# Picking x through 64-column matmul pairs in one PSUM bank, and one more picked step

## The edit

Before, a tile was picked by two full-width matmuls (high and mid part, 128 columns, one for each stream, each into a PSUM bank of its own) and by two of 64 columns (the low part, the halves of the array for the two streams); all low parts of a step's tiles came first and then the full-width ones. A picked step's first layer contracted over 128 rows, which added the parts. Now each of the three parts is a 64-column matmul for each stream, stream 0 into partitions 0 to 63 and stream 1 into 64 to 127 of one bank, where the three parts add up; a tile's six matmuls stand together. ScalarE copies 512 columns of it in place of 1024, into the buffer that the early gathered steps use, and the first layer of a picked step is that of the early steps, over 64 rows for each stream. The freed bank serves the table's building in the prologue. 29 steps are picked in place of 28.

```diff
--- before.py
+++ after.py
@@ -48,7 +48,7 @@
     AS = 4
     NOH = 14
     AHEAD = 5
-    PICKED = 28
+    PICKED = 29
     REST = 8
     NX = 12
     NXB = 8
@@ -204,7 +204,6 @@
         xg = best[:, GE:3 * GE].rearrange("p (u e) -> p u e", u=2)
         onehot = best[0:SR, 3 * GE:5 * GE].bitcast(bf16).rearrange("p (u h e) -> p u h e", u=2, h=2)
         pick = best[:, 5 * GE:5 * GE + 2 * TG * 2 * SL].rearrange("p (u n s) -> p u n s", u=2, s=SL)
-        xp = best[:, 7 * GE:9 * GE].rearrange("p (h e) -> p h e", h=2)
         a_st = oh[:, :, :].rearrange("p n e -> p (n e)")[:, 0:2 * AS * TG * NPC * HID]\
             .rearrange("p (s t h w c) -> p s t h w c", s=AS, t=TG, h=2, w=NPC)
 
@@ -235,19 +234,20 @@
         ps_h = pb("ps_h", [HID, 2, GE])
         ps_mr = pb("ps_mr", [P, GE])
         ps_acc = pb("ps_acc", [P, GE])
-        ps_g = pb("ps_g", [P, 2, GE])
+        ps_g = pb("ps_g", [P, GE])
+        ps_t = pb("ps_t", [P, GE])
         ps_k = pb("ps_k", [P, GE])
 
         acc_v = ps_acc[0:ROWS, 0:WB * C1].rearrange("p (w c) -> p w c", c=C1)
         slots_ps = ps_acc[:, GE - SL:GE]
         slots_v = slots_ps.rearrange("p (a n) -> p a n", a=1).to_broadcast([P, TG * 2, SL])
         ps_xt = [ps_x, ps_k]
-        ps_a = [ps_x, ps_mr, ps_k, ps_g[:, 1, :]]
+        ps_a = [ps_x, ps_mr, ps_k, ps_t]
         ps_order = ps_acc[0:1, 0:1]
         node_keys_ps = ps_k[0:PN, :].bitcast(bf16)
-        ps_sum = ps_g[:, 0, 0:1]
-        ps_var = ps_g[:, 0, 1:2]
-        ps_bias = ps_g[:, 0, 2:3]
+        ps_sum = ps_g[:, 0:1]
+        ps_var = ps_g[:, 1:2]
+        ps_bias = ps_g[:, 2:3]
         ps_slot = ps_mr[0:SR, 0:1]
         ps_tail = ps_mr[0:ROWS, 0:WB + 1]
         last_keys_ps = ps_acc[:, 0:TG * NW]
@@ -697,7 +697,7 @@
 
                 def take_picked(k):
                     act.wait_ge(segment_ps, picked.index(k) + 1)
-                    act.activation(xp, ps_g[:, :, :], ACT.Copy).then_inc(x_sb, 1)
+                    act.activation(xg[:, k % 2, :], ps_g[:, :], ACT.Copy).then_inc(x_sb, 1)
 
                 def take_rows(j):
                     act.wait_ge(turn_ps, j + 1)
@@ -1161,31 +1161,18 @@
             pe.wait_ge(flag_ready, 1)
             windowed = pe.value_load(in_order[0:1, 0:1], min_val=0, max_val=1)
             with pe.If(windowed == 1):
-                def wide(n):
-                    t = n % TN
-                    for h in range(2):
-                        last = pe.matmul(ps_g[:, h, :], xtab[0:PN, t, 0:2, :].rearrange("p w c -> p (w c)"),
-                                         oh[0:PN, n % NOH, h * GE:(h + 1) * GE], start=t == 0, stop=t == TN - 1)
-                    if t == TN - 1:
-                        last.then_inc(segment_ps, 1)
-
-                def narrow(n):
-                    for h in range(2):
-                        pe.matmul(ps_g[h * C:(h + 1) * C, h, :], xtab[0:PN, n % TN, 2, :],
-                                  oh[0:PN, n % NOH, h * GE:(h + 1) * GE], start=False, stop=False)
-
                 def select(n, upto):
-                    if n < upto and n % TN == 0:
-                        parts = (wide, narrow)
-                    else:
-                        parts = (narrow, wide)
                     for m in range(n, upto):
+                        t = m % TN
                         if m < TN and (m % TG == 0 or m == n):
                             pe.wait_ge(x_lo, m // TG + 1)
                         pe.wait_ge(oh_ready, m + 1)
-                        parts[0](m)
-                    for m in range(n, upto):
-                        parts[1](m)
+                        for w in range(NPC):
+                            for h in range(2):
+                                last = pe.matmul(ps_g[h * C:(h + 1) * C, :], xtab[0:PN, t, w, :], oh[0:PN, m % NOH, h * GE:(h + 1) * GE],
+                                                 start=(t == 0 and w == 0), stop=(t == TN - 1 and w == NPC - 1))
+                        if t == TN - 1:
+                            last.then_inc(segment_ps, 1)
 
                 def last_piece(m, i, h):
                     pe.wait_ge(last_r_ready, h + 1)
@@ -1239,11 +1226,8 @@
 
                 def hidden_src(k):
                     for h in range(2):
-                        if k in picked:
-                            last = pe.matmul(ps_h[:, h, :], w_xs[:, :], xp[:, h, :], start=False, stop=True)
-                        else:
-                            last = pe.matmul(ps_h[:, h, :], w_xs[h * C:(h + 1) * C, :], xg[h * C:(h + 1) * C, k % 2, :],
-                                             start=False, stop=True)
+                        last = pe.matmul(ps_h[:, h, :], w_xs[h * C:(h + 1) * C, :], xg[h * C:(h + 1) * C, k % 2, :],
+                                         start=False, stop=True)
                     last.then_inc(hid_ps, 1)
 
                 def sums_of(j):
```

## What the kernel has to compute

```python
mean = jnp.mean(x, axis=0)
var = jnp.mean(jnp.square(x - mean), axis=0)
xn = (x - mean) * jax.lax.rsqrt(var + BN_EPS) * gamma + beta
xi = xn[dst]
xj = xn[src]
feat = jnp.concatenate([xi, xj - xi], axis=-1)
h = jax.nn.relu(feat @ W1 + b1)          # W1: 128 x 128
msg = h @ W2 + b2                        # W2: 128 x 64
agg = jax.ops.segment_max(msg, dst, num_segments=N_NODES)
agg = jnp.where(jnp.isfinite(agg), agg, 0.0)
# the result:
x = _layernorm(x + jax.nn.relu(agg), axis=-1)
```

## The kernel as it stood

| what | before |
|---|---|
| median of 3 runs | 1714.04 us |
| profiled execution: its own time | 1715.18 us |
| profiled execution: span | 1713.2 us |
| TensorE matmul busy | 1632.5 us (95%) |
| TensorE weight load busy | 876.6 us (51%) |
| VectorE busy | 1292.6 us (75%) |
| ScalarE busy | 872.0 us (51%) |
| GpSimd busy | 1286.0 us (75%) |
| mean granted clock | 0.972 |

### One profiled run, no edit

One profiled execution on the slowest core, in us unless ns is written; L12 is line 12 of the kernel. 1 busy time (PEld: TensorE's weight loads), 2 busy tenths in 40 slices (PEclk: granted clock), 3 DMA queues, 4 the chain that ended last, 5 costly groups with the idle time before them and its releaser, 6 DMA issues.

```text
span 1713.2 us, 31981 instructions
## 1 busy us (share of the span) xinstructions
PE 1632.5 (95%) x12305; PEld 876.6 (51%) x12305; DVE 1292.6 (75%) x2070; ACT 872.0 (51%) x968; POOL 1286.0 (75%) x1356
## 2 busy tenths in 40 slices
PE   4579999999999999999999999999999999999994
PEld 3334555555555555555555555555555555555553
DVE  5558787787877877878778778778787787877853
ACT  4455555455455454555455455555455445555552
POOL 7777777777777777777777777777777777777775
PEclk8579999999999999999999999999999999999996
DMA  7744444454444444434444444444444544444341
GB/s 177 224 131 118 104 117 119 117 126 106 118 111 127 112 118 119 125 100 123 112 126 118 105 127 124 113 117 106 127 118 101 129 110 124 124 104 125 96 99 26
DMA packets 132833, 202.32 MB, mean 118 GB/s; under 512 B 74828, under 2 KB 76937, under 8 KB 132648
## 3 DMA queue, kind: packets, MB, share of 16 engines
q0 software_dynamic: 43440, 85.03, 24.1%
q1 hardware_dynamic: 87946, 115.04, 21.4%
q10 hardware_dynamic: 1294, 0.20, 0.1%
HBM read 189.19 MB, written 12.60 MB: 118 GB/s over the span
## 4 chain that ended last, share of the span: by engine, by line
PE 91%; ACT 3%; DVE 2%; SPq 2%; DMA 1%; issue 1%; ACTq 1%; POOLq 0%; DVEq 0%
PE ps_g L1167 35%; PE ps_g L1174 17%; PE ps_mr L1211 11%; PE ps_h L1226 8%; PE ps_mr L1217 5%; PE ps_acc L1255 5%; PE ps_h L1236 5%; PE ps_h L1243 3%; DMA a_dram<-oh 1%; DMA src_t<-in_src 1%; PE ps_h L1245 1%; ACT hid L709 0%; DVE runmax L1014 0%; ACT best L665 0%; ACT best L661 0%
## 5 line engine op out<-in xcount | busy, mean ns | idle before, releaser
L532 POOL DMA_INDIRECT xb<-b_dram,src_ix x1248 | 1182.3, 947 | 380.4 <-issue 339.0
L940 DVE TENSOR_SCALAR oh<-ps_k 128x1024 bf16<-128x1024 bf16 x1372 | 849.7, 678 | 1.0
L1167 PE MATMUL ps_g<-oh,xtab 128*128 128x512 bf16 x2744 | 625.6, 380 | 0.0
L1167 PEld LDWEIGHTS ps_g<-oh,xtab 128*128 128x128 bf16 x2744 | 252.8, 98 | 348.2 <-issue 66.4
L704 ACT ACTIVATE best<-ps_mr 128x512 f32<-128x512 f32 x196 | 116.9, 596 | 536.0 <-PE ps_mr L1217 536.0
L1174 PE MATMUL ps_g<-oh,xtab 128*64 128x512 bf16 x2744 | 329.6, 379 | 0.8 <-DVE oh L940 0.8
L993 DVE TENSOR_TENSOR best<-ps_acc,last_key 128x336 f32<-128x336 f32 x196 | 99.0, 505 | 267.4 <-PE ps_mr L1217 267.4
L709 ACT ACTIVATE hid<-ps_h,bias 128x1024 f32<-128x1024 f32 x196 | 218.2, 1113 | 161.5 <-PE ps_h L1236 106.6
L1014 DVE TENSOR_TENSOR_SCAN runmax<-rb,runmax,ps_mr 128x512 f32<-128x512 bf16 x196 | 249.9, 1275 | 65.4 <-PE ps_mr L1211 63.8
L1211 PE MATMUL ps_mr<-hid,w 128*64 128x512 f32 x784 | 215.0, 627 | 17.9 <-ACT best L704 16.7
L665 ACT ACTIVATE best<-best,ones 126x1024 bf16<-126x1024 bf16 x196 | 225.2, 1149 | 6.4
(11 more groups left out here) (181 smaller groups left out, 537.3 us busy)
## 6 DMA issues: line engine op xcount, KB each, us to landing
kb<-keys_dram SPq DMA_DIRECT2D x98, 504.0 KB
rb<-reset_dram SPq DMA_DIRECT2D x98, 256.0 KB
xb<-b_dram,src_ix POOLq DMA_INDIRECT x1248
src_t<-in_src SPq DMA_DIRECT2D x56, 256.0 KB
aw<-a_dram SPq DMA_DIRECT2D x196, 31.5 KB
a_dram<-oh SPq DMA_DIRECT2D x6, 672.0 KB, 3.6
xwin<-xp_dram SPq DMA_DIRECT2D x196, 10.5 KB
out<-y SPq DMA_DIRECT2D x182, 10.5 KB
```

Of the source, the lines that this page charges most:

```text
L532: pool.indirect_dma_start(xb[:, u, t, h, :], None, b_dram[:, :], bass.IndirectOffsetOnAxis(ap=src_ix[:, b, q + t, h:h + 1], axis=0))\
L940: dve.tensor_scalar(oh[0:PN, n % NOH, :], node_keys_ps, n % TN + 0.5, None, ALU.is_equal).then_inc(oh_ready, 1)
L1167: last = pe.matmul(ps_g[:, h, :], xtab[0:PN, t, 0:2, :].rearrange("p w c -> p (w c)"), oh[0:PN, n % NOH, h * GE:(h + 1) * GE], start=t == ...
```

## Measured

The kernel now needs 0.82% more time.

The changed kernel takes 1728.49 us (median of 8 runs, 1725.22 to 1732.0) against 1714.44 us (median of 8, 1712.74 to 1716.83): ratio 1.0082, 95% interval 1.0069 to 1.0095. It is 14 us slower; 1729 us was forecast.

A forecast was written before the change was run, and what follows sets the result against it. TensorE was taken to bound the kernel: 1714 us plus 4 for picking, less 18 for the first layer, plus 31.4 for the 29th step, about 1731, taken as 1729 us; range 1714 to 1738.

The forecast's parts named there:

- TensorE sets the time: Whole kernel: TensorE's own work is 91% of the chain of waits, busy 95% of the span; only its work is counted.
- Three 64-column pairs cost what two full-width matmuls and a pair did: Picking, a step of 7 tiles: three pairs per tile take 4.48 us, about 4.67 us in all in place of 4.65.
- Pairs in one bank might lose their overlap: Picking: named as a risk on the slower side, for pairs that write one bank; no separate size or chance.
- Leaving the pairs costs a little more than before, 4 us over all steps: End of each step's picks: about 0.13 us as today, perhaps 0.05 more ahead of the transposes; some 4 us over 190 steps.
- The early form of the first layer saves 0.65 us in 28 steps, 18 us: Picked steps' first layer: matmuls 1.13 us in place of 1.88, less 0.1 for the switch of row form.
- The 29th step costs 31.4 us: Added picked step: 49 tiles of 0.64 us; its first layer costs about what the transposes it replaces did.
- The 8 gathers fewer buy nothing if TensorE is the limit: GpSimd's stream: it loses 8 gathers, 10 us, counted as no gain if TensorE is the limit.
- The rival that GpSimd was the true limit: Whole kernel: GpSimd's stream limits, 8 gathers of 1.25 us fewer give 1704 us; faster by over 0.2% got 0.16.
- its sum of 1731: Whole kernel: 1714 + 4 - 18 + 31.4 = about 1731 us; 1729 taken, as the 4 us may be none.

## Afterwards

### Why the prediction was right

The main cause of the 14 us: the 29th picked step gives TensorE, which is busy for 1447.5 of the 1450 us between 150 and 1600, 49 more tiles at 0.648 us each, 31.8 us, and the cheaper form of the picked steps gives back only 18 us of it.

- **TensorE sets the time: right, as far as the two kernels compared go.** The same old form with one more picked step, and so 8 gathers fewer, was 37.5 us slower (ratio 1.0218, interval 1.019 to 1.0245). Had GpSimd been the limit, it would have been faster. In the changed kernel the last gather starts 44.6 us before the end (1678.9 of 1723.5), in the kernel before 27.7, and TensorE's matmuls wait for a gather in neither.
- **Three 64-column pairs cost what two full-width matmuls and a pair did: right.** The prediction had 0.64 us for a tile, from 0.2135 us a pair, and about 0.02 us more for a step. After, 4 tiles take 2.69 us and 8 take 5.28: 0.648 us for a tile, 0.216 us for a pair of 512 columns, which is also what one full-width matmul took (3.03 us for 14). With only the high and middle parts put as pairs the kernel kept its time (ratio 0.9997, interval 0.9981 to 1.0012). The Trainium skill, page "TensorE: Matmul & The Clock Gate", section "Step-by-step: what each phase is for", has 216 ns between back-to-back matmuls of 512 columns; the trace agrees, 0.216 us for one full-width matmul and for one pair.
- **Pairs in one bank might lose their overlap: they don't.** Two matmuls that write the two halves of one bank's partitions ran at 0.216 us for the pair.
- **Leaving the pairs costs a little more than before, 4 us over all steps: right for a step, but not seen in the time.** A step of n tiles takes 0.648 n plus 0.10 us, as before, and the transposes behind it 0.49 us to the next group in place of 0.44. For 7 tiles that is 5.12 us in place of 5.09, some 5 us over 160 steps. It comes back in the 28 steps that begin a picked step's tiles, where the old form had the full-width matmuls first: 9 tiles and the transposes took 6.55 us (167.04 to 173.59), now 6.42 (166.54 to 172.96), and the picks begin 0.1 us sooner behind the sums. That is an estimate from single steps; the sum said 4 us, "may be none", and with pairs for the high and middle parts alone, which lengthens the transposes likewise, the kernel kept its time. The Trainium skill, "TensorEngine Tiling (Array Packing)", section "Key Properties", says that a change of tiling mode drains TensorE; the trace agrees as far as it goes: about 0.10 us is spent once where 64-column picks are followed by 128-column work, and none behind full-width picks.
- **The early form of the first layer saves 0.65 us in 28 steps, 18 us: right.** The matmuls last 1.13 us in place of 1.88, and the two ahead of them take 0.09 us longer (0.1 was estimated), which leaves 0.66 us. The new form with 28 picked steps and 16 gathers left out took 1696.78 us, 18.4 us less than before (ratio 0.9885, interval 0.9859 to 0.9912). The predicted sum without the 29th step, 1714 + 4 - 18, is 1700, or 1696 without the 4 us. One gather was still waited for there, 1.7 us near the end, so TensorE's own saving may be a little more.
- **The 29th step costs 31.4 us: right.** 49 times 0.648 is 31.8 us, and 1728.5 less 1696.8, the same form and TensorE never waiting much for gathers, is 31.7 us (two comparisons on different occasions, so to within some 3 us).
- **"The 8 gathers fewer buy nothing if TensorE is the limit": this sentence was too simple, and hides the use of the 29th step.** With the new form and all the gathers of 28 picked steps the kernel took 1715.44 us, as before (ratio 0.9998, interval 0.9985 to 1.001). The 18 us that TensorE no longer needs don't show, since it then waits 13.4 us for gathers, 7.0 us of it in one place, and 16 gathers fewer bring 18.7 us. The waits alone are less than that, and TensorE's lower clock behind them makes up for it: after the wait of 7.0 us the granted clock was 0.50, and the work behind it took 2.9 us more than at 1.00; after one of 3.7 us it took 1.7 us more (4.43 from the 8 transposes to the next picks in place of 2.76). With these, 13.4 is 18.0, and less the 1.7 us that is still waited with 16 gathers fewer, 16.3; the two profiled spans differ by 15.5 us (1711.9 and 1696.4). So before the change both engines were nearly at their limit together. Without the 29th step the change is worth nothing, and with it 14 us are lost: one picked step relieves GpSimd by 10 us and loads TensorE with 32. The rival that GpSimd was the true limit was wrong for before and after, and right for the kernel in between. That the forecast met the time to 1 us is in part luck: it took 2 us off its sum of 1731 by judgement, and runs of one kernel spread over 4 to 9 us.

What was expected of the new form with 28 picked steps, 1707 to 1710 us against 1715.44, missed too. It allowed the kernel to shrink by the 5 us that lay between the last gather and TensorE's need of it. In the profiled executions that slack did shrink by 5.4 us (27.7 to 22.3 us from the last gather to the end), but the last gather itself started 4.1 us later, at 1689.6 in place of 1685.5, with as many gathers. The step that failed is the stream taken as fixed.

What stays open: why the gathers of that kernel ended 4 us later; and why the old form lost 37.5 us with the extra step where 33 was worked out. The interval covers both, and the profiled spans are 34.9 us apart, with 3.2 us more of waits for ScalarE.

### What to carry to other kernels

Price a change that moves work between two nearly full engines on both: here one unit moved costs 32 us on the one and frees 10 us on the other, so it only pays where the first has more than that to spare. A saving on the busiest engine is worth no more than the slack of the next one. This slack is read at the last place where the consumer can be made to wait, as earlier waits add nothing to a later one; and a stream that nearly fills the time is given a margin, as here it moved by 4 us between two kernels with the same gathers. Compare pieces of TensorE's work from start to start of groups, since their busy times count the drain of each group, overlap, and made 49 tiles more look like 2 us less.

### What the hardware showed

Two 64-column bf16 matmuls of 512 columns, 128 rows deep, one into partitions 0 to 63 and one into 64 to 127 of one PSUM bank, run fully side by side for 54 matmuls on end, at 0.216 us for the pair, the pace of one full-width matmul. The weight loads hide as well: 8526 of them, 110 ns in the mean, were busy 493.8 us beside the matmuls' 953.3. Doubling the matmuls of the high and middle parts left the group's busy time at 625.4 us against 625.6.

TensorE's granted clock was 1.00 (2.4 GHz) while it worked without a pause, 0.50 (1.2 GHz) in the 5.3 us after a wait of 7.0 us for a gather, and 1.00 again from 1381 us. Eight fp32 transposes took 1.94 us at the lower clock and 1.04 at the higher.
